# TensorE takes the one-hot chunks of an edge ordering one step behind VectorE, and VectorE compares bf16 numbers

## The chip, the cores and the metric

The kernel runs on one core of a Trainium2 chip. The metric is the device time of one execution in microseconds (us); less is better. TensorE (PE) does the matrix products, VectorE (DVE) and ScalarE (ACT) the elementwise work, GpSimd (POOL) issues the indirect transfers, SyncE (SP) the plain ones.

## The reference, cut to what matters

A graph with 10000 nodes, 10000 edges and 768 numbers per node goes through two blocks of two graph-attention layers each. The edges arrive sorted by `dst`.

```python
def gat_layer(x, W, a_src, a_dst, b, src, dst):
    h = x @ W                                     # 10000 x 768 x 768
    e = leaky_relu((h @ a_src)[src] + (h @ a_dst)[dst], 0.2)
    w = exp(e - segment_max(e, dst)[dst])
    alpha = w / segment_sum(w, dst)[dst]
    return segment_sum(h[src] * alpha[:, None], dst) + b

x = layernorm(x + layer2(relu(layer1(x))))        # with self loops, 1 head
x = layernorm(x + layer4(elu(layer3(x))))         # layer3: 8 heads, no self loops
```

## The kernel before, in words

Nodes are handled in 79 tiles (`NTILE`) of 128 rows. A plan (`make_plan`) writes one sequence of items: 79 items of kind X (the product `x @ W1` of one tile, stored to the table `h1` in memory), a gap of 6 empty steps, then the items of the four layers (A, B, K, C, D). Every engine runs through the same numbered steps `g` and works in each on items near `seq[g]`. Steps 0 to 78 are thus the X stage, and item A, which gathers rows of `h1`, comes only when all of it is stored.

An X step has this shape. TensorE does `product(it, 0)` and `product(it, 1)` (L827): two halves of 384 and 386 columns, each of 6 chunks times 3 matmuls, since each f32 number is split into a high and a low part; 36 matmuls in all. ScalarE makes the high part of the transposed input, `t_hi` (L653), and VectorE the low part, `t_lo` (L887), both for `seq[g + 1]` and into one of two buffers. VectorE moves the two halves of the result out of PSUM into `hrow` (L913): half 1 of item `g - 1` first, then `t_lo`, then half 0 of item `g`. SyncE stores `hrow` and loads the next inputs.

Beside that the X stage works out an order of the nodes by degree, in `sort_steps(g)`, which VectorE and TensorE call at the end of their step:

- Steps 2 to 9 make two histograms of the edge ends, in 4 chunks of up to 20 edge columns each. VectorE writes `one_b` (L1124, 20 x 128 comparisons per partition: low 7 bits of the node number against the lane numbers) and `one_a` (L1125, 20 x 79 comparisons: its high bits) as bf16, with two buffers that alternate by step, and adds one to `p_hot`. TensorE waits for `p_hot` and does 20 (in each fourth chunk 19) bf16 matmuls of 79 columns (L837), and adds one to `p_hist`. VectorE at step `g` waits for `p_hist` of `g - 3`, so that the buffer that it overwrites has been read.
- Steps 10 to 13 turn the histograms into classes (L1129 to L1139), counts and bases (L1142 to L1173, L843 to L857) and positions (L1178 to L1190). With the positions, GpSimd starts its own chain (L543 to L561): 79 scattered writes of the order, one load of it, 79 and 90 indirect gathers.
- Step 38 turns the order that GpSimd has loaded (L861), step 39 makes the indices of the gathers.

The numbers compared (`lane`, `hi7`, `lo7`) are small integers, at most 127, held as f32.

The queue order of TensorE in a step is written out by hand:

```python
product(it, 0)
nxt = item(g + 2)
if nxt is not None and "turn" in nxt.no:
    turn(nxt)
if mine:
    product(it, 1)
sort_steps(g)
```

Of the kernel before, what the change touches and what calls it, by code (L numbers as in the profile page):

```python
# [16 lines left out]
BF16 = mybir.dt.bfloat16  # L17
# [5 lines left out]
P = 128  # L23
# [51 lines left out]
NTILE = 79  # L75
# [204 lines left out]
def fast_path(nc, net, ext, sem, out):  # L280
# [13 lines left out]
    with ExitStack() as ctx:  # L294
# [39 lines left out]
        with ExitStack() as early:  # L334
            def pb(name, shape, dt=F32):
                return early.enter_context(nc.sbuf_tensor(name, shape, dt))

            ident_i = pb("f_ident_i", [P, P], I32)
            lane_i = pb("lane_i", [P, P], I32)
            lane = pb("lane", [P, P])  # L340
            absent = pb("absent", [P, NTILE])
            before_bf = pb("before_bf", [P, P], BF16)
            before_f = pb("before_f", [P, P])
            ones_bf = pb("ones_bf", [P, P], BF16)
            ones_f = pb("ones_f", [P, P])
            low_row = pb("low_row", [1, 5])
            high_row = pb("high_row", [1, NR + 1])
            edge_i = pb("edges_i", [P, 3, NTILE], I32)
            edge_f = pb("edges_f", [P, 2, NTILE])
            hi7_i = pb("hi7_i", [P, 2, NTILE], I32)  # L350
            lo7_i = pb("lo7_i", [P, 2, NTILE], I32)
            hi7 = pb("hi7", [P, 2, NTILE])
            lo7 = pb("lo7", [P, 2, NTILE])
            where_f = pb("where_f", [P, NTILE])
            where_i = pb("where_i", [P, NTILE], I32)
            falls = pb("f_falls", [P, NTILE])
            worst = pb("f_worst", [P, 4])
            one_a = [pb(f"one_a{i}", [P, 20, NTILE], BF16) for i in range(2)]
            one_b = [pb(f"one_b{i}", [P, 20, P], BF16) for i in range(2)]
            degree = pb("in_deg", [P, NTILE])  # L360
            source = pb("source", [P, NTILE])
            code = pb("code", [P, NTILE])
            classes = pb("classes", [P, BLK, NTILE], BF16)
            tall = pb("tall", [NTILE, BLK])
            cum = pb("cum", [P, CLS])
            inner_base = pb("inner_base", [NTILE, BLK])
            gap = pb("filler", [P, 4])
            diag = pb("base_diag", [NTILE, BLK, NTILE])
            placed = pb("placed", [P, CLS, NTILE])
            pos_f = pb("pos_f", [P, NTILE])  # L370
            late = pb("late", [P, NTILE])
            pos_w = pb("pos_wide", [P, NTILE + 1], I32)
            pos_i = pb("pos_i", [P, NTILE], I32)
            facts = pb("facts", [P, NTILE, 3], I32)
            node_i = pb("node_id_i", [P, NTILE], I32)
            pair = pb("pair", [P, NTILE, 2], I32)
            order_i = pb("order_i", [NTILE, 3 * P], I32)
            order_f = pb("order_f", [NTILE, P, 3])
            at_f = pb("at_f", [P, NTILE])
            deg_f = pb("deg_f", [P, NTILE])  # L380
            take_f = pb("take_f", [P, NCOL])
            take_i = pb("take_i", [P, NCOL], I32)
            zero_row = pb("zero_row", [1, RW])
# [9 lines left out]
        s = {n: sem("f_" + n) for n in names}  # L393
# [392 lines left out]
        def tensor_program(pe):  # L786
# [42 lines left out]
                ins.then_inc(s["prod"], 2 if it.narrow else 1)  # L829

            def sort_steps(g):
                if 2 <= g <= 9:
                    j, c = divmod(g - 2, 4)
                    pe.wait_ge(s["p_hot"], g - 1)
                    o = psum[:, 4, 0:NTILE] if j == 0 else psum[:, 7, 0:NTILE]
                    for k in range(20 * c, min(NTILE, 20 * c + 20)):
                        ins = nc.tensor.matmul(o, one_b[g % 2][:, k - 20 * c, :], one_a[g % 2][:, k - 20 * c, :],  # L837
                                               start=(k == 0), stop=(k == NTILE - 1))
                    ins.then_inc(s["p_hist"], 1)
                if g == 10:  # L840
                    pe.wait_ge(s["p_class"], 1)
                    for c in range(BLK):
                        ins = nc.tensor.matmul(psum[0:NTILE, 5, c:c + 1], classes[:, c, :], ones_bf[:, 0:1], start=True, stop=True)  # L843
                    ins.then_inc(s["p_tall"], 1)
                if g == 11:
                    pe.wait_ge(s["p_tallf"], 1)
                    nc.tensor.matmul(psum[0:NTILE, 5, 32:32 + BLK], before_f[0:NTILE, 0:NTILE], tall[:, :], start=True, stop=True)
                    nc.tensor.matmul(psum[:, 5, 64:64 + BLK], ones_f[0:NTILE, :], tall[:, :], start=True, stop=True).then_inc(s["p_base"], 1)
                if g == 12:
                    pe.wait_ge(s["p_diag"], 1)  # L850
                    for i, bank in enumerate((6, 7, 4)):
                        o = psum[:, bank, 0:PB * NTILE]
                        nc.tensor.matmul(o, before_bf[:, :], classes[:, PB * i:PB * i + PB, :].rearrange("p c a -> p (c a)"), start=True, stop=False)
                        ins = nc.tensor.matmul(o, ones_f[0:NTILE, :], diag[:, PB * i:PB * i + PB, :].rearrange("p c a -> p (c a)"), start=False, stop=True)
                    ins.then_inc(s["p_place"], 1)
                    pe.wait_ge(s["p_viol"], 1)
                    nc.tensor.matmul(psum[:, 5, 96:97], ones_f[:, :], worst[:, 3:4], start=True, stop=True).then_inc(s["p_flag"], 1)  # L857
                if g == 38:
                    pe.wait_ge(s["p_loadf"], 1)
                    for j in range(3):  # L860
                        ins = nc.tensor.transpose(psum[:, 4, j * P:j * P + NTILE], order_f[:, :, j], ident[0:NTILE, 0:NTILE])  # L861
                    ins.then_inc(s["p_idx"], 1)
# [17 lines left out]
        def vector_program(dve):  # L880
# [215 lines left out]
            def sort_steps(g):  # L1096
                if g == 1:
# [15 lines left out]
                    for j, i in enumerate((0, 2)):  # L1113
                        nc.vector.tensor_scalar(hi7_i[:, j, :], edge_i[:, i, :], 7, None, ALU.arith_shift_right)
                        ins = nc.vector.tensor_scalar(lo7_i[:, j, :], edge_i[:, i, :], P - 1, None, ALU.bitwise_and)
# [3 lines left out]
                if 2 <= g <= 9:  # L1119
                    j, c = divmod(g - 2, 4)  # L1120
                    k0, k1 = 20 * c, min(NTILE, 20 * c + 20)
                    if g > 3:
# [1 line left out]
                    nc.vector.tensor_tensor(one_b[g % 2][:, 0:k1 - k0, :], bcast(lo7[:, j, k0:k1], 2, P), bcast(lane[:, :], 1, k1 - k0), ALU.is_equal)  # L1124
                    nc.vector.tensor_tensor(one_a[g % 2][:, 0:k1 - k0, :], bcast(hi7[:, j, k0:k1], 2, NTILE), bcast(lane[:, 0:NTILE], 1, k1 - k0),  # L1125
                                            ALU.is_equal).then_inc(s["p_hot"], 1)
                if g == 10:
                    dve.wait_ge(s["p_hist"], 8)
                    link("p_dve", nc.vector.tensor_scalar(degree[:, :], psum[:, 4, 0:NTILE], float(NR), None, ALU.min))  # L1129
                    nc.vector.tensor_copy(classes[:, CLS, :], degree[:, :])  # L1130
                    nc.vector.tensor_scalar(source[:, :], psum[:, 7, 0:NTILE], 1.0, None, ALU.min)
                    link("p_dve", nc.vector.scalar_tensor_tensor(out=code[:, :], in0=degree[:, :], scalar=2.0, in1=absent[:, :], op0=ALU.mult, op1=ALU.add))
                    link("p_dve", nc.vector.scalar_tensor_tensor(out=source[:, :], in0=degree[:, :], scalar=5.0, in1=source[:, :], op0=ALU.is_ge, op1=ALU.max))
                    link("p_dve", nc.vector.tensor_tensor(code[:, :], code[:, :], source[:, :], ALU.add))
                    for c in range(CLS):
                        ins = nc.vector.tensor_scalar(classes[:, c, :], code[:, :], float(CODES[c]), None, ALU.is_equal)
                    ins.then_inc(s["p_class"], 1)
                    nc.vector.tensor_reduce(worst[:, 1:2], psum[:, 4, 0:NTILE], AX.X, ALU.max)
                    nc.vector.tensor_copy(edge_f[:, :, :], edge_i[:, 0:2, :])  # L1139
                if g == 11:  # L1140
                    dve.wait_ge(s["p_tall"], 1)
                    nc.vector.tensor_copy(tall[:, :], psum[0:NTILE, 5, 0:BLK]).then_inc(s["p_tallf"], 1)  # L1142
                    link("p_dve", nc.vector.scalar_tensor_tensor(out=where_f[:, :], in0=lo7[:, 1, :], scalar=float(NTILE + 1), in1=hi7[:, 1, :],
# [5 lines left out]
                    link("p_dve", nc.vector.tensor_scalar(worst[:, 1:2], worst[:, 1:2], float(NR), None, ALU.is_gt))  # L1149
                    link("p_dve", nc.vector.tensor_tensor(worst[:, 0:1], worst[:, 0:1], worst[:, 1:2], ALU.add))  # L1150
                    link("p_dve", nc.vector.memset(worst[:, 1:4], 0.0))
                if g == 12:
                    dve.wait_ge(s["p_base"], 1)
                    link("p_dve", nc.vector.tensor_reduce(gap[:, 0:1], psum[:, 5, 64:68], AX.X, ALU.add))
                    link("p_dve", nc.vector.tensor_scalar(gap[:, 1:2], gap[:, 0:1], -1.0, float(SRC0), ALU.mult, ALU.add))
# [15 lines left out]
                    link("p_dve", nc.vector.tensor_tensor(worst[0:1, 2:3], worst[0:1, 2:3], low_row[:, 4:5], ALU.add))  # L1171
                    link("p_dve", nc.vector.tensor_tensor(worst[:, 2:3], worst[:, 2:3], worst[:, 1:2], ALU.add))
                    nc.vector.tensor_tensor(worst[:, 3:4], worst[:, 2:3], worst[:, 0:1], ALU.add).then_inc(s["p_viol"], 1)  # L1173
                if g == 13:
                    dve.wait_ge(s["p_place"], 1)
                    for i, bank in enumerate((6, 7, 4)):
                        n = PB if i < 2 else PB - 1
                        ins = nc.vector.tensor_tensor(placed[:, PB * i:PB * i + n, :], classes[:, PB * i:PB * i + n, :],  # L1178
                                                      psum[:, bank, 0:n * NTILE].rearrange("p (c a) -> p c a", a=NTILE), ALU.mult)
# [16 lines left out]
                if g == 39:  # L1196
# [5 lines left out]
                    for r, (l, u) in enumerate(SPANS):  # L1202
                        ins = nc.vector.tensor_scalar(placed[:, r, l:u], at_f[:, l:u], float(r), None, ALU.add)
# [24 lines left out]
            for g in range(-1, hi_step):  # L1228
# [45 lines left out]
                if g in plan.split:  # L1274
                    w, c = plan.split[g]
# [1029 lines left out]
```

## Time and profile before

| | |
|---|---|
| median of 3 runs | 2213.35 us (2211.69 to 2215.48) |
| profiled execution | 2215.3 us, span 2213.6 us |
| TensorE busy | 1770.8 us (80%), mean granted clock 0.889 |
| VectorE busy | 1522.6 us (69%) |
| GpSimd busy | 866.2 us (39%) |
| ScalarE busy | 746.5 us (34%) |

The span is the time that the profiler shows between the first and the last instruction. The busy share of TensorE counts a matmul until its modelled end, so it says whether TensorE had work, not how fast that went. The granted clock of a stretch is 1.00 at 2.4 GHz and 0.50 at 1.2 GHz. The X stage takes the first 575 us of the span, its steps 2 to 13 those from 43 to 156 us.

### The profile page before, as it was taken

The page shows a single profiled execution, that of the slowest core. Times are in us where ns is not written, and L with a number is a line of the kernel's source. Part 1 is how long each engine was busy: PE and PEld are TensorE (multiplying, and loading weights), DVE is VectorE, ACT ScalarE, POOL GpSimd, SP SyncE. Part 2 cuts the span into 40 slices and gives each one's busy share as a digit, 9 for nine tenths or more (in the row PEclk, how much of TensorE's full clock was granted, in tenths as well). Part 3 has the DMA queues.
Part 4 walks back from the last instruction along what each step waited for, and adds up shares of the span by engine and source line. Part 5 has one row for each costly group of instructions (what it writes and reads, how often), then busy time and mean ns, then how long its engine had stood idle before and what let it go on. Part 6 is the DMA issues. An engine that isn't in the chain of part 4 may idle for free.

```text
span 2213.6 us, 29747 instructions
## 1 busy us (share of the span) xinstructions
PE 1770.8 (80%) x10226; PEld 1747.9 (79%) x10226; DVE 1522.6 (69%) x3495; ACT 746.5 (34%) x1920; POOL 866.2 (39%) x845
## 2 busy tenths in 40 slices
PE   5889999999898999999999997997427799850000
PEld 4779999999898999999999997997427799750000
DVE  5564443333259987754268987898888889966996
ACT  1001111111111111111137774666654233344664
POOL 0007776770324442430005444333444332126673
PEclk9899999999998999999999998998668899855555
DMA  4327743444556775764258888998785555439995
GB/s 148 90 79 151 146 125 125 128 129 123 195 192 218 245 227 172 222 206 134 79 151 302 284 308 285 318 320 285 239 290 193 152 184 164 129 116 317 345 355 206
DMA packets 133161, 446.92 MB, mean 202 GB/s; under 512 B 26053, under 2 KB 26070, under 8 KB 133002
## 3 DMA queue, kind: packets, MB, share of 16 engines
q0 software_dynamic: 54944, 231.30, 33.8%
q1 hardware_dynamic: 77050, 210.90, 28.9%
q10 hardware_dynamic: 1008, 2.75, 0.3%
q8 instruction: 82, 1.34, 0.3%
q14 instruction: 77, 0.63, 0.1%
HBM read 299.06 MB, written 145.80 MB: 201 GB/s over the span
## 4 chain that ended last, share of the span: by engine, by line
PE 62%; DVE 22%; issue 4%; ACT 4%; DMA 3%; POOL 3%; DVEq 0%; ACTq 0%; POOLq 0%
PE psum L827 57%; DVE acc L1031 4%; PE psum L804 4%; POOL ring L568 2%; DVE acc L1029 2%; DVE st L1038 2%; DVE ring L1013 1%; DVE st L1039 1%; DVE t_lo L896 1%; DVE one_b L1124 1%; DMA ring<-h,pairs 1%; DVE hrow L913 1%; DVE xone L1057 1%; ACT xone L744 1%; DMA ring<-h,idx_h 1%
## 5 line engine op out<-in xcount | busy, mean ns | idle before, releaser
L827 PE MATMUL psum<-w_hi,t_hi 128*128 128x384 f32 (+3 forms) x2988 | 1042.0, 349 | 77.2 <-DVE t_lo L896 43.8
L827 PE MATMUL psum<-w_lo,t_hi 128*128 128x384 f32 (+3 forms) x2988 | 1025.5, 343 | 0.0
L827 PE MATMUL psum<-w_hi,t_lo 128*128 128x384 f32 (+3 forms) x2988 | 1022.7, 342 | 0.0
L827 PEld LDWEIGHTS psum<-w_hi,t_hi 128*128 128x128 f32 x2988 | 583.1, 195 | 83.0 <-DVE t_lo L896 46.2
L827 PEld LDWEIGHTS psum<-w_lo,t_hi 128*128 128x128 f32 x2988 | 583.6, 195 | 0.0
L827 PEld LDWEIGHTS psum<-w_hi,t_lo 128*128 128x128 f32 x2988 | 583.6, 195 | 0.0
L913 DVE TENSOR_TENSOR hrow<-psum,bias 128x384 f32<-128x384 f32 x382 | 210.9, 556 | 462.3 <-PE psum L827 459.6
L657 ACT ACTIVATE t_hi<-psum 128x384 fp32r<-128x384 f32 x356 | 154.9, 487 | 572.0 <-PE psum L827 547.7
L1031 DVE SCALAR_TENSOR_TENSOR acc<-ring,al,acc 128x768 f32<-128x768 f32 x219 | 223.4, 1020 | 7.7
L568 POOL DMA_INDIRECT ring<-h,pairs x180 | 189.2, 1051 | 86.9 <-issue 59.4
L653 ACT CAST t_hi<-xrow 128x768 fp32r<-128x768 f32 x79 | 66.0, 836 | 461.3 <-PE psum L827 461.3
L605 POOL DMA_INDIRECT xrow<-in_xp,perm x79 | 75.0, 950 | 343.2 <-DVE acc L1031 160.6
L579 POOL DMA_INDIRECT ring<-h,perm x79 | 79.2, 1002 | 316.0 <-DVE acc L1031 189.8
L804 PE MATMUL psum<-f_ident,xone 128*128 128x128 f32 x594 | 90.8, 294 | 96.7 <-DVE xone L1057 71.8
L804 PEld LDWEIGHTS psum<-f_ident,xone 128*128 128x128 f32 x594 | 76.4, 152 | 103.8 <-issue 100.9
L568 POOL DMA_INDIRECT ring<-h,idx_q x79 | 85.8, 1087 | 165.9 <-DVE acc L1017 114.4
L744 ACT ACTIVATE xone<-acc,rs 128x768 f32<-128x768 f32 x130 | 133.3, 1025 | 16.9 <-DMA out<-xone,perm_out 13.4
L568 POOL DMA_INDIRECT ring<-h,idx_h x90 | 104.1, 1156 | 63.0 <-DMA h<-hrow 30.5
L896 DVE TENSOR_TENSOR t_lo<-psum,t_hi 128x384 fp32r<-128x384 f32 x198 | 100.5, 549 | 28.7 <-ACT t_hi L657 28.2
L560 POOL DMA_INDIRECT pairs<-edge_ends,take_i x90 | 87.1, 968 | 30.9 <-issue 27.1
L887 DVE TENSOR_TENSOR t_lo<-xrow,t_hi 128x768 fp32r<-128x768 f32 x79 | 75.6, 957 | 24.5 <-ACT t_hi L653 24.5
L546 POOL DMA_INDIRECT order<-facts,pos_i x79 | 82.5, 1044 | 24.1 <-issue 24.1
(181 smaller groups left out, 1779.4 us busy)
## 6 DMA issues: line engine op xcount, KB each, us to landing
h<-hrow SPq DMA_DIRECT2D x190, 385.0 KB, 4.0
ring<-h SPq DMA_DIRECT2D x79, 385.0 KB, 6.2
xrow<-in_xt SPq DMA_DIRECT2D x76, 384.0 KB, 3.9
x<-xone SPq DMA_DIRECT2D x51, 384.0 KB, 5.6
xrow<-x SPq DMA_DIRECT2D x51, 384.0 KB, 6.4
h<-hrow SPq DMA_DIRECT2D x50, 388.0 KB, 4.9
raw<-in_L_gnn_W SPq DMA_DIRECT2D x18, 384.0 KB, 6.0
ring<-h,pairs POOLq DMA_INDIRECT x180, 6.4
```

Source lines behind the costliest of these rows:

```text
L546: nc.gpsimd.indirect_dma_start(out=net.perm_t[:, :], out_offset=bass.IndirectOffsetOnAxis(ap=pos_i[:, a:a + 1], axis=0), in_=facts[:, a, : ...
L560: nc.gpsimd.indirect_dma_start(out=pairs[:, k, :], out_offset=None, in_=net.pair_t[:, :], in_offset=bass.IndirectOffsetOnAxis(ap=take_i[:, ...
L568: nc.gpsimd.indirect_dma_start(out=ring[:, slot, 0:w], out_offset=None, in_=table[:, :], in_offset=bass.IndirectOffsetOnAxis(ap=ids(col), ...
L579: nc.gpsimd.indirect_dma_start(out=ring[:, slot, 0:D + 2], out_offset=None, in_=net.h1[:, :], in_offset=bass.IndirectOffsetOnAxis(ap=perm[ ...
L657: nc.scalar.activation(t_hi[q % 2][:, 3 * h:3 * h + 3, :], turned(it.buf["turn"], h), ACT.Relu if it.kind == "A" else ACT.Copy).then_inc(s ...
L744: nc.scalar.activation(xone[it.buf["x1"]][:, :], acc[it.buf["agg"]][:, :], ACT.Identity, bias=r[:, 6:7], scale=r[:, 5:6]).then_inc(s["x1"], 1)
L804: ins = nc.tensor.transpose(ps_t[b][:, k // 3, (k % 3) * P:(k % 3 + 1) * P], x[:, k * P:(k + 1) * P], ident[:, :])
L827: ins = nc.tensor.matmul(ps_h[q % 2][:, half, c0:c1], a_[q % 2][:, k, :], b_[i][:, k, half * HC + c0:half * HC + c1], start=start, stop=stop)
L887: nc.vector.tensor_tensor(t_lo[q % 2][:, :, :], xrow[it.buf["xr"]][:, :].rearrange("p (k n) -> p k n", n=P), t_hi[q % 2][:, :, :].bitcast( ...
L896: nc.vector.tensor_tensor(o, x, y, ALU.subtract).then_inc(s["lo"], 1)
L913: nc.vector.tensor_tensor(h[:, half * HC:half * HC + n], p[:, half, 0:n], b[:, half * HC:half * HC + n], ALU.add).then_inc(s["evac_dve"], 1)
L1031: ins = nc.vector.scalar_tensor_tensor(out=o[:, :], in0=row(i), scalar=a[:, i:i + 1], in1=o[:, :], op0=ALU.mult, op1=ALU.add)
```

## The change

TensorE does each chunk of the histograms one step later than VectorE makes it: VectorE still compares in steps 2 to 9, TensorE multiplies in steps 3 to 10, after both halves of that step's product. All that follows the histograms, on both engines, moves one step back: steps 10 to 13 become 11 to 14. Steps 38 and 39 stay. Apart from that `lane`, `hi7` and `lo7` are held as bf16. The wait of VectorE for `p_hist` and the two buffers stay as they are.

```diff
-            lane = pb("lane", [P, P])
+            lane = pb("lane", [P, P], BF16)
...
-            hi7 = pb("hi7", [P, 2, NTILE])
-            lo7 = pb("lo7", [P, 2, NTILE])
+            hi7 = pb("hi7", [P, 2, NTILE], BF16)
+            lo7 = pb("lo7", [P, 2, NTILE], BF16)
...
             def sort_steps(g):
-                if 2 <= g <= 9:
-                    j, c = divmod(g - 2, 4)
-                    pe.wait_ge(s["p_hot"], g - 1)
+                if 3 <= g <= 10:
+                    j, c = divmod(g - 3, 4)
+                    pe.wait_ge(s["p_hot"], g - 2)
                     o = psum[:, 4, 0:NTILE] if j == 0 else psum[:, 7, 0:NTILE]
                     for k in range(20 * c, min(NTILE, 20 * c + 20)):
-                        ins = nc.tensor.matmul(o, one_b[g % 2][:, k - 20 * c, :], one_a[g % 2][:, k - 20 * c, :],
+                        ins = nc.tensor.matmul(o, one_b[(g - 1) % 2][:, k - 20 * c, :], one_a[(g - 1) % 2][:, k - 20 * c, :],
                                                start=(k == 0), stop=(k == NTILE - 1))
                     ins.then_inc(s["p_hist"], 1)
-                if g == 10:
+                if g == 11:
                     pe.wait_ge(s["p_class"], 1)
...
-                if g == 11:
+                if g == 12:
                     pe.wait_ge(s["p_tallf"], 1)
...
-                if g == 12:
+                if g == 13:
                     pe.wait_ge(s["p_diag"], 1)
...
-                if g == 10:
+                if g == 11:
                     dve.wait_ge(s["p_hist"], 8)
...
-                if g == 13:
+                if g == 14:
                     dve.wait_ge(s["p_place"], 1)
```

The lines down to `p_diag` are TensorE's, the last two hunks VectorE's, whose two steps between them move in the same way.

## Rows read from the trace of the kernel before

**Rows 1.** The page: granted clock in 40 slices, chain by engine.

```profile
PEclk9899999999998999999999998998668899855555
...
PE 62%; DVE 22%; issue 4%; ACT 4%; DMA 3%; POOL 3%; DVEq 0%; ACTq 0%; POOLq 0%
```

**Rows 2.** Busy time by windows: stretch, PE, PEld, DVE, ACT, POOL, granted clock, DMA, GB/s.

```profile
400.00:500.00 100.00, 100.00 (x573) 100.00 (x572) 32.52 (x48) 13.38 (x16) 75.51 (x79) 1.00 0.46 124
```

**Rows 3.** The chain that ended last, in step 3: start us, us, what.

```profile
51.73 0.94 PE psum L837 x20
52.67 4.78 PE psum L827 x18
...
57.55 0.56 DVE hrow L913
58.11 2.73 DVE one_b L1124
60.84 1.73 DVE one_a L1125
...
62.61 0.94 PE psum L837 x20
```

**Rows 4.** Groups by form from 46.6 to 128.4 us: busy us, mean ns | idle before.

```profile
L827 PE MATMUL psum<-w_hi,t_hi 128*128 128x384 f32 x48 | 20.1, 419 | 0.0
...
L827 PE MATMUL psum<-w_hi,t_hi 128*128 128x386 f32 x49 | 16.6, 338 | 0.0
...
L837 PE MATMUL psum<-one_a,one_b 128*128 128x79 bf16 x158 | 8.5, 216 | 15.6 <-DVE one_a L1125 15.6
```

**Rows 5.** Timeline of VectorE behind the comparisons of step 3.

```profile
62.94 0.95 DVE L887 TENSOR_TENSOR t_lo<-xrow,t_hi 128x768 fp32r<-128x768 f32 x1
```

**Rows 6.** Timeline of TensorE: the last matmul of the product of step 2.

```profile
49.40 0.34 PE L827 MATMUL psum<-w_hi,t_lo 128*128 128x386 f32 x1
```

**Rows 7.** The chain: a chunk of 19, what follows the last chunk, step 38.

```profile
84.11 0.90 PE psum L837 x19
...
125.12 3.25 PE psum L827 x18
...
321.61 0.31 PE psum L861 x3
```

**Rows 8.** Timeline of VectorE: the move out of the last product of the X stage.

```profile
574.54 0.56 DVE L913 TENSOR_TENSOR hrow<-psum,bias 128x386 f32<-128x386 f32 x1 [2.54 <-PE psum L827]
```

**Rows 9.** Windows of 4 us; columns as in Rows 2.

```profile
52.00:56.00 4.00, 4.00 (x31) 4.00 (x28) 1.01 (x2) 0.00 (x0) 0.00 (x0) 0.65 0.66 195
...
116.00:120.00 4.00, 4.00 (x26) 4.00 (x25) 1.04 (x3) 0.00 (x0) 0.00 (x0) 1.00 0.70 197
```

**Rows 10.** Timeline of TensorE in the stage of item A: short transposes between products.

```profile
598.16 0.82 PE L804 MATMUL psum<-f_ident,ring 128*128 128x128 f32 x6
598.73 0.42 PE L827 MATMUL psum<-w_hi,t_hi 128*128 128x386 f32 x1
598.99 0.34 PE L827 MATMUL psum<-w_lo,t_hi 128*128 128x386 f32 x1
```

**Rows 11.** Timeline of GpSimd: first and last instructions of its ordering chain, first of item A.

```profile
166.71 0.59 POOL L543 DMA_DIRECT2D positions<-pos_wide  x1 [164.15 <-DVE pos_wide L1186]
...
277.99 0.60 POOL L549 DMA_DIRECT2D order_i<-order  x1 [4.12 <-DMA order<-facts,pos_i]
...
498.35 0.94 POOL L560 DMA_INDIRECT pairs<-edge_ends,take_i  x1 [0.30 <-issue]
579.70 0.94 POOL L579 DMA_INDIRECT ring<-h,perm  x1 [80.41 <-DMA h<-hrow]
```

**Rows 12.** Other VectorE work on mixed or scattered operands, up to 300 us: busy us, mean ns.

```profile
L1181 DVE TENSOR_REDUCE pos_f<-placed 128x79 f32<-128x1343 f32 x1 | 2.6, 2597 | 0.0
...
L1178 DVE TENSOR_TENSOR placed<-classes,psum 128x474 f32<-128x474 bf16 (+1 forms) x3 | 1.7, 613 | 0.0
```

**Rows 13.** The chain: the first two of six f32 matmuls of step 12.

```profile
150.10 1.58 PE psum L854 x2
```

More of the change, by code:

```diff
@@ L1139, in sort_steps @@
                     nc.vector.tensor_copy(edge_f[:, :, :], edge_i[:, 0:2, :])
-                if g == 11:
+                if g == 12:
                     dve.wait_ge(s["p_tall"], 1)
@@ L1151, in sort_steps @@
                     link("p_dve", nc.vector.memset(worst[:, 1:4], 0.0))
-                if g == 12:
+                if g == 13:
                     dve.wait_ge(s["p_base"], 1)
```

## The prediction

> **What bounds the kernel now.** I read the page first, then windows of the X stage, the chain, the groups, and timelines of single steps. TensorE carries 62% of the chain, VectorE 22% [rows 1]. In the undisturbed X stage TensorE is busy in every microsecond at granted clock 1.00, and VectorE for only a third of the time [rows 2]. So there the matmuls set the time, and a step's length is got from them: step 38 ends its transposes at 321.61 + 0.31 = 321.92 us [rows 7], and the products of the 40 steps from 39 to 78 are through by about 574.5 [rows 8]; (574.5 - 321.9) / 40 = 6.31 us for a step of 36 matmuls.
>
> In steps 2 to 9 it is otherwise. Here the chain alternates: half 0 of the product (TensorE), move out 0.56, `one_b` 2.73, `one_a` 1.73 (VectorE), the 20 histogram matmuls 0.94 (TensorE), and half 0 of the next product [rows 3]. From chunk to chunk that takes 62.61 - 51.73 = 10.88 us, against 6.31 + 0.94 = 7.25 of work. Only half 1 of the product, 18 matmuls or 3.17 us, lies beside VectorE's 5.02 + 0.1 us. The rest is a wait: TensorE waits for `one_a` 8 times, 15.6 us together [rows 4]. It also loses clock: the matmuls of half 0 show a mean of 419 ns where those of half 1 show 338 [rows 4]; the windows show a granted clock of 0.65 right behind a wait, that is mostly the 1.2 GHz level, while behind a later wait of the same kind it stays 1.00 [rows 9].
>
> **How much there is to win.** The last matmul of step 2's product starts at 49.40 and gives way 0.17 us later, at 49.57 [rows 6]. The product of step 10 starts at 125.12 [rows 7]. Between them lie 7 products (steps 3 to 9) and 8 chunks. At full clock a chunk of 20 takes 0.94 [rows 3] and one of 19 takes 0.90 [rows 7], so 6 x 0.94 + 2 x 0.90 = 7.4 us; the products take 7 x 6.31 = 44.2. Together 51.6 of 125.12 - 49.57 = 75.6 us. The surplus is 24.0 us: 15.6 of waits, and by difference 8.4 of low clock.
>
> **TensorE one step behind.** The matmuls are the same in number, shape and order. The chunk of step g is now wanted at the end of step g + 1, and its comparisons end in step g, so TensorE finds it ready if VectorE keeps up. TensorE's step becomes 6.31 + 0.93 = 7.24 us, eight of them 57.9, from 49.57 to 107.5, where the product of step 11 begins. Now the product of step 10 begins at 125.12 and that of step 11 at least 6.31 later. The difference per tile of products is again 125.12 + 6.31 - 107.5 = 24 us (rounded).
>
> Does VectorE keep up? Its round in a step, if it never waits: from the move of half 0 at 57.55 to the end of `t_lo` at 62.94 + 0.95 = 63.89, so 6.34 us [rows 3, 5], plus some 0.1 for the semaphore from TensorE. That is 0.8 us less than TensorE's 7.24. VectorE ends its comparisons about 1.0 us into TensorE's next step (3.17 + 0.1 + 0.56 + 4.46 - 7.24), moves half 1, makes `t_lo` by 2.5 us, and waits until 3.2 for the next half 0. `t_lo` is wanted by TensorE only at 7.24, the cleared PSUM half later still. `t_hi` of ScalarE comes right behind the end of the previous half 1. The store and load that SyncE issues behind the move of half 1 go out some 1.5 us late relative to TensorE, and have most of a step and three steps, respectively; in the rows before they land in 4 to 6 us. VectorE's wait for `p_hist` of g - 3 is for a chunk that TensorE now does at the end of step g - 1, and VectorE asks after half 0 of step g: met already. So the cover of VectorE's 4.46 us is the whole next product; if it were gone, the 15.6 us would come back.
>
> **The moved steps.** Steps 11 to 14 have the same operations as 10 to 13 had, against the same product beside them, so their waits stay: VectorE does no sorting in step 10, but steps 11 to 14 begin from the same state. I cost the move at nothing in itself. The six f32 matmuls of the bases take 0.79 each in the chain [rows 13] at the low level; whether the clock falls there again is chance, which I put at 3 us either way. The move delays GpSimd's chain by one step of 6.31 us, and the 24 us gained bring it forward, so it starts some 18 us earlier. It is not on the path: the order is loaded at about 278 and wanted at the end of step 38 at 321.6, a slack of some 40 us that becomes 34 [rows 7, 11]; its last gather is issued at 498.35, and item A starts at 579.70 behind the last store of the X stage [rows 11], a slack of 80 that becomes 74. Behind item A nothing hangs on absolute time; all of it moves forward with the X stage. No DMA is added, and in SP's queue none changes its place.
>
> **bf16 numbers.** VectorE's comparisons (8 of `one_b`, 8 of `one_a`) take about 1.07 ns per element now: 2.73 us for 2560 [rows 3]. No row shows one with bf16 inputs. Below, half of that: VectorE would have 2.2 us more slack, worth 0 behind TensorE's 7.24. Above, the product of a bf16 and an f32 operand at L1178 takes 613 ns for 448 elements on average, 1.37 ns each with its fixed part [rows 12]: the pair would take 4140 x 1.37 = 5.7 us, VectorE's round 7.7, and the loss would be 8 x 0.4 = 3.5 us. I take no change, nearest to the row of the very same instruction, thus 0 in the sum. The casts that make the three tensors are 3 short instructions ahead of step 2 in VectorE's slack.
>
> On this the Trainium skill speaks against the second half of the change: "Vector Engine (DVE) Microarchitecture Reference", section 5.1, has two results per cycle for two 2-byte sources with unit steps, but measured a source that repeats one element 16 times at one result per cycle, and here `lo7` and `hi7` are repeated 128 and 79 times. By it the comparisons stay at 4.46 us, by the general rule of that page they would fall to some 2.2 (an estimate: half of 4.46); no row here shows either, and behind TensorE the sum is 24 by both.
>
> **The sum.** 15.6 + 8.4 = 24.0 us less. Against the profiled execution: 2215.3 - 24.0 = 2191.3, a span of 2189.6. That execution lay 1.95 above the median of the runs; from the median, 2213.35 - 24.0 = 2189.4.
>
> **Rivals.**
> *The clock keeps dipping.* The dips stand behind each histogram chunk as well as behind a wait, and it may be the short matmuls (47 ns each) that do it. Then only the waits go: 2213.35 - 15.6 = 2197.7. For it: dips in most of the steps. Against: in item A's stage six short transposes stand between products without a wait ahead, and the matmuls behind them take 420 and then 340 ns, which is full clock [rows 10]; and some chunks pass without a dip even now [rows 9]. "TensorE: Matmul & The Clock Gate" of the Trainium skill, section "A second HAM failure mode", tells of small idle gaps between groups of matmuls that make the clock go back and forth; by it this rival gains, while the rows of item A, where groups change every half step, speak against.
> *VectorE becomes the bound.* If the comparisons with bf16 cost what the scattered reduction L1181 costs, 2597 / 1343 = 1.93 ns per element [rows 12], the pair takes 8.0 us and VectorE's round 6.44 + 3.55 = 10.0; eight steps lose 8 x 2.75 = 22 us, and the time is about 2211. From a pair of 5.3 us on, some of the gain is lost. Against: that row reads with a long stride, these do not.
> *Slower.* TensorE works without a pause, and the clock stays at 1.2 GHz in steps 3 to 10. A matmul of a product is then spaced by twice 0.175, a product takes 12.6 us and a chunk about 1.9: eight steps 116 against 57.9, and the time is 2189.4 + 58 = 2247. The end is later than now if the low level holds for over 24 / 58 = 41% of the stage. Against: hundreds of microseconds without a pause at 1.00 [rows 2].
> *The gain is given back.* GpSimd's chain or the stores would set the start of item A. That needs 74 us of slack to be gone; I give it almost nothing.
>
> **Numbers.** The full gain 0.77, the clock dips 0.13, VectorE bound 0.04, slower 0.03, the rest (given back, a wait that I overlook) 0.03. The likeliest gives 2189.4. Its own range is 2184 to 2195: 3 us for the clock in the moved steps, 3.5 for the comparisons, and 2 for the spread of the runs. For 8 in 10 I go to the clock rival, 2197.7 and a bit: 2183 to 2200. A measurement of this kernel tells about 0.2% (4.4 us) from no change; the first two cases and half of the third are faster by more. Faster 0.93, within 0.2% 0.03, slower 0.04.
>
> **What would show it.** In the profile after: the chunks L837 start right behind a product, with next to no idle time put down to `one_a`; the eight steps take about 7.2 us each, with L913 half 0 the only place where VectorE waits; the granted clock in 50 to 105 us is near 1.00; the product of step 11 starts near 107.5; L543 of GpSimd starts near 149 (before 166.71); the last move of the X stage is near 550.5 (before 574.54), and item A follows at about 556. The comparisons keep their 2.8 and 1.8 us. Wrong would be: VectorE without idle time in these steps, 384-column matmuls still near 420 ns, or a wait ahead of item A that has grown.

## The result and the profile after

The changed kernel takes 2192.01 us (median of 4 runs, 2190.50 to 2193.26), the kernel before 2212.52 us beside it (4 runs, 2211.24 to 2215.48). The ratio is 0.9904, with a 95% interval of 0.9892 to 0.9916: 21 us less, between 19 and 24. The forecast was 2189.4 us, 24.0 less, in a range of 2183 to 2200.

The profiled execution took 2190.5 us with a span of 2188.9, which is 24.7 us less span than before. That pair flatters the change a little: the profiled execution of before was among the longest of its kernel, that of after the shortest of its own.

The page, with the same two lines as in [rows 1]:

```profile
PEclk9999999999999999999999998998668899855555
...
PE 65%; DVE 21%; ACT 5%; issue 4%; DMA 3%; POOL 1%; DVEq 0%; ACTq 0%; POOLq 0%
```

The third digit, which covers 111 to 166 us before and 109 to 164 after, and the fourth are alike; the second, 8 before, is 9 now. The chain through the ordering's steps tells more (start us, us, what; compare [rows 3]):

```profile
39.92 15.80 PE psum L827 x90
55.72 0.78 PE psum L837 x20
56.50 6.39 PE psum L827 x36
62.89 0.78 PE psum L837 x20
...
105.89 0.74 PE psum L837 x19
106.63 3.24 PE psum L827 x18
...
131.01 0.57 PE psum L853
131.59 1.58 PE psum L854 x2
```

Nothing of VectorE stands in it from step 3 to 10: product and chunk follow each other on TensorE alone, 62.89 - 55.72 = 7.17 us from chunk to chunk where it was 10.88. The product of step 11 begins at 106.63. The bases' matmuls of step 13 still stand behind VectorE and still take 0.79 each, as in [rows 13].

The groups by form from 49.6 to 108 us, as in [rows 4]:

```profile
L827 PE MATMUL psum<-w_hi,t_hi 128*128 128x384 f32 x50 | 17.5, 350 | 0.0
...
L1124 DVE TENSOR_TENSOR one_b<-lo,lane 128x2560 bf16<-128x2560 bf16 x6 | 16.9, 2815 | 0.0
...
L827 PE MATMUL psum<-w_hi,t_hi 128*128 128x386 f32 x48 | 16.2, 338 | 0.0
...
L1125 DVE TENSOR_TENSOR one_a<-hi,lane 128x1580 bf16<-128x1580 bf16 x6 | 10.8, 1798 | 0.0
...
L837 PE MATMUL psum<-one_a,one_b 128*128 128x79 bf16 x158 | 7.4, 201 | 0.0
```

The 384-column matmuls went from 419 to 350 ns, and the idle time before the chunks from 15.6 to 0. VectorE's comparisons read bf16 now and take as long as before, 2815 and 1798 ns against 2814 and 1797. The windows show no dip, that is no stretch below a granted clock of 1.00, from 50 to 105 us (columns as in [rows 2]):

```profile
50.00:105.00 55.00, 55.00 (x420) 53.89 (x419) 47.16 (x39) 6.12 (x8) 0.00 (x0) 1.00 0.47 129
```

VectorE's timeline, its first round of the stage (in step 2) and what follows the comparisons of step 3, to be laid beside [rows 5]:

```profile
46.34 0.56 DVE L913 TENSOR_TENSOR hrow<-psum,bias 128x384 f32<-128x384 f32 x1 [0.50 <-PE psum L827]
...
58.05 0.95 DVE L887 TENSOR_TENSOR t_lo<-xrow,t_hi 128x768 fp32r<-128x768 f32 x1
59.83 0.56 DVE L913 TENSOR_TENSOR hrow<-psum,bias 128x384 f32<-128x384 f32 x1 [0.84 <-PE psum L827]
```

It waits 0.84 us for half 0 of step 4; from 49 to 108 us it waits 8.8 us for TensorE in 8 places. GpSimd's ordering chain and item A, with [rows 11] as their partners:

```profile
148.38 0.60 POOL L543 DMA_DIRECT2D positions<-pos_wide  x1 [145.81 <-DVE pos_wide L1186]
...
482.42 0.95 POOL L560 DMA_INDIRECT pairs<-edge_ends,take_i  x1 [0.30 <-issue]
554.81 0.94 POOL L579 DMA_INDIRECT ring<-h,perm  x1 [71.44 <-DMA h<-hrow]
```

The chain starts 18.3 us earlier, ends 72 us ahead of item A, and item A starts 24.9 us earlier. From there to the end it is 2213.6 - 579.70 = 1633.9 us before and 2188.9 - 554.81 = 1634.1 after: nothing is given back.

### The profile page after: what moved, and what is told of

It is laid out like the page before. It is cut to its first block, busy times and chain, and to the rows that moved or that the text cites. A ratio compares the mean times of both kernels' runs of the same rounds, so it can differ in the third digit from the quotient of the medians.

```text
span 2188.9 us, 29747 instructions
## 1 busy us (share of the span) xinstructions
PE 1762.2 (81%) x10226; PEld 1740.5 (80%) x10226; DVE 1522.3 (70%) x3495; ACT 746.5 (34%) x1920; POOL 868.2 (40%) x845
## 3 DMA queue, kind: packets, MB, share of 16 engines
q1 hardware_dynamic: 77050, 210.90, 29.3%
q10 hardware_dynamic: 1008, 2.75, 0.3%
## 4 chain that ended last, share of the span: by engine, by line
PE 65%; DVE 21%; ACT 5%; issue 4%; DMA 3%; POOL 1%; DVEq 0%; ACTq 0%; POOLq 0%
PE psum L827 60%; DVE acc L1031 5%; PE psum L804 4%; DVE acc L1029 2%; DVE st L1038 2%; DVE st L1039 1%; DVE ring L1013 1%; DVE t_lo L896 1%; ACT xone L744 1%; POOL ring L568 1%; DVE xone L1057 1%; DVE acc L1017 1%; DVE mv L1041 1%; DVE al L974 1%; ACT rs L708 1%
```

## The experiments

All of them were timed beside the kernel before, in two groups. Its median was 2213.43 us beside the first group (the lag alone, bf16 alone, the filled wait, `one_a` twice) and 2214.06 us beside the second (`one_b` twice, unit steps, the bases).

**The lag alone.** The changed kernel with f32 numbers:

```diff
-            lane = pb("lane", [P, P], BF16)
+            lane = pb("lane", [P, P])
...
-            hi7 = pb("hi7", [P, 2, NTILE], BF16)
-            lo7 = pb("lo7", [P, 2, NTILE], BF16)
+            hi7 = pb("hi7", [P, 2, NTILE])
+            lo7 = pb("lo7", [P, 2, NTILE])
```

> The changed kernel with lane, hi7 and lo7 back at f32; the one-step lag stays. Theory (TensorE sets the step of 7.17 us, bf16 is worth nothing): the same as the changed kernel, ratio to before 0.990, some 21 us less; comparisons 2.8 and 1.8 us as in both kernels. Rival (the bf16 numbers bring part of the gain): a ratio nearer to 1, 0.993 or more.

Measured: ratio 0.9898 (0.9883 to 0.9913), median 2191.71 us. The eight chunks stand 7.15 to 7.19 us apart, in the changed kernel 7.13 to 7.18. Within what these runs resolve (3 us), the lag is the whole change.

**bf16 alone.** The three tensors in bf16 in the kernel before.

> The kernel before with the three tensors in bf16 and no lag. Here the comparisons lie open: 4.46 us of each step minus what half 1 of the product covers. Theory (same rate with bf16, since one source repeats an element): comparisons 2.8 and 1.8 us, ratio 1.000 within 0.1%. Rival (two results per cycle): a pair of 2.3 us, no wait for one_a left, 15 to 24 us less. Its X stage is also a second look at how often the clock dips in the old order: 5 to 8 of 8 chunks.

Measured: ratio 1.0002 (0.9993 to 1.0011). The groups of VectorE show 2815 and 1798 ns, and TensorE waits 15.6 us again. Here the comparisons lie open, so a faster one would have shown. The clock dips as before: the seven halves 0 behind the chunks take 29.3 us in the chain in both kernels, against 7 x 3.25 = 22.8 at full clock.

```profile
50.98 1.02 PE psum L837 x20
52.00 4.70 PE psum L827 x18
...
72.70 0.94 PE psum L837 x20
73.63 3.26 PE psum L827 x18
```

That is the chain of this kernel: a chunk with a dip behind it (4.70 us for 18 matmuls) and one without (3.26). Five of the eight dip.

**The wait filled with work.** In the kernel before, TensorE does 10 more matmuls before each wait. Their result, in an unused PSUM bank, is read by nobody.

```diff
+                    for _ in range(10):
+                        nc.tensor.matmul(psum[:, 6, 0:HC], w_hi[0][:, 0, 0:P], w_hi[0][:, 0, 0:HC], start=True, stop=True)
                     pe.wait_ge(s["p_hot"], g - 1)
```

> The kernel before, in which TensorE does 10 matmuls of 384 columns into an unused PSUM bank before each wait for one_a in steps 2 to 9 (extra work whose result nobody reads; 1.75 us of the 1.95 us wait). The wait in time stays, the idleness goes. Theory (the idle time brings the clock down): no dips, the granted clock 1.00 in 50 to 125 us, and some 8 us less than before (ratio 0.996). Rival (the histogram's short matmuls bring it down): the dips stay and the time is that of before, 1.000, or a little more.

Measured: ratio 0.9961 (0.9947 to 0.9974), 8.5 us less by the medians, and in the chain the product of step 10 begins at 116.62 where it began at 125.12:

```profile
50.81 0.94 PE psum L839 x20
...
60.15 0.94 PE psum L839 x20
...
116.62 3.25 PE psum L827 x18
```

That is 8.5 us again, but 0.9 of it lies ahead of the first chunk, at 50.81 here and at 51.73 before. From the first chunk on 7.6 us are gained. The dips of the kernel before add up to nearly the same in its chain: its seven halves 0 take 6.5 us more than at full clock, and three of its chunks (1.40, 0.99 and 1.47 us) 1.0 more. More work makes the kernel faster. The windows of this kernel:

```profile
50.00:125.00 75.00, 72.84 (x541) 69.98 (x540) 50.93 (x66) 6.69 (x8) 0.00 (x0) 1.00 0.34 95
```

No dip is left, with the short matmuls of the histogram all in place. At this pace it is not these that bring the clock down, and the term of the clock is measured apart from that of the waits: 7.6 us, where the prediction had 8.4.

**VectorE past its slack.** The changed kernel, with `one_a` written twice in each of the eight steps, the same values over the first:

```diff
+                    link("p_dve", nc.vector.tensor_tensor(one_a[g % 2][:, 0:k1 - k0, :], bcast(hi7[:, j, k0:k1], 2, NTILE),
+                                                          bcast(lane[:, 0:NTILE], 1, k1 - k0), ALU.is_equal))
                     nc.vector.tensor_tensor(one_a[g % 2][:, 0:k1 - k0, :], bcast(hi7[:, j, k0:k1], 2, NTILE), bcast(lane[:, 0:NTILE], 1, k1 - k0),
                                             ALU.is_equal).then_inc(s["p_hot"], 1)
```

> The changed kernel, in which VectorE writes one_a twice in each of the 8 steps, the second time over the first: 1.72 us more per step. Theory (VectorE has 0.8 us of slack per step): its round of 6.34 + 1.72 + 0.1 = 8.2 us passes TensorE's 7.17, so 8 x 1.0 = 8 us later than the changed kernel, ratio 0.994 (some 13 us less than before), with VectorE never waiting in these steps. Rival (VectorE's slack is larger than said, or the buffers absorb it): no loss against the changed kernel, 0.990.

Measured: ratio 0.9906 (0.9891 to 0.9921), median 2193.37 us. The expected loss of 8 us (ratio 0.994) missed. The rival's 0.990 lies inside the interval, so the times alone do not tell a small loss from none; the trace does. VectorE's round is what was said, with no idle time in it; from its timeline, 62.19 - 54.11 = 8.08 us:

```profile
54.11 0.55 DVE L913 TENSOR_TENSOR hrow<-psum,bias 128x384 f32<-128x384 f32 x1
...
62.19 0.55 DVE L913 TENSOR_TENSOR hrow<-psum,bias 128x384 f32<-128x384 f32 x1
```

But in its chain the product of step 11 begins only 3.64 us after the 106.63 of the changed kernel, or 3.97 us when it is counted from the first chunk (55.39 here, 55.72 there), not 8 x 0.91 = 7.3:

```profile
55.39 0.78 PE psum L837 x20
...
110.27 3.46 PE psum L827 x18
```

Item A starts at 558.30, 3.5 us later. VectorE is 0.9 us later in each round, and TensorE notices only when what it needs next is not there. Its own timeline shows which that is, at step 6 to 7:

```profile
84.97 0.94 PE L837 MATMUL psum<-one_a,one_b 128*128 128x79 bf16 x20 [0.16 <-DVE one_a L1127]
86.30 0.44 PE L827 MATMUL psum<-w_hi,t_hi 128*128 128x384 f32 x1 [0.39 <-DVE t_lo L887]
```

Not only the chunk is late, but `t_lo` of the next product too. So the stage had about 3.3 us of credit (7.3 less 3.97) that is used once. To see whether it is a credit or a slack that each step has anew, VectorE's load was raised further.

**Further past it.** `one_b` written twice in place of `one_a`, in the same manner.

```diff
+                    link("p_dve", nc.vector.tensor_tensor(one_b[g % 2][:, 0:k1 - k0, :], bcast(lo7[:, j, k0:k1], 2, P),
+                                                          bcast(lane[:, :], 1, k1 - k0), ALU.is_equal))
```

> The changed kernel, in which VectorE writes one_b twice in each of the 8 steps: 2.73 us more per step, a round of 9.07 us against TensorE's 7.17. With one_a twice (8.07 per round) the stage ended 3.6 us late, not 8 x 0.9 = 7.2. Theory (the lag gives VectorE a credit once, of about 3.6 us, beside 0.8 us per step): 8 x 1.9 - 3.6 = 11.6 us later than the changed kernel, ratio 0.996. Rival (each step has more slack than worked out, and the loss per step is half of the round's excess): 15.2 / 2 = 7.6 us later, 0.994.

Measured: ratio 0.9946 (0.9932 to 0.9959), median 2201.12 us, 9.1 us above the changed kernel. In the chain the product of step 11 begins 12.15 us later; VectorE's round, 64.60 - 55.49, is 9.11 us:

```profile
109.92 8.12 PE psum L827 x36
118.05 0.74 PE psum L837 x19
118.78 3.31 PE psum L827 x18
...
143.59 0.80 PE psum L854 x2
144.38 0.20 PE psum L853
144.58 1.29 PE psum L854 x2
...
146.27 1.58 PE psum L854 x2
```

The excess is 8 x 1.94 = 15.5 us, less 12.15: a credit of 3.4, beside 3.3 with the smaller load. The stage speaks for the credit (11.6 was expected) and against half the loss per step (7.6). One dip came back: the product of step 10 takes 8.12 us, behind waits of 1.21 us for `one_a` and 0.40 for `t_lo`. It costs next to nothing, since `t_lo` for step 11 ends only at 117.68 + 0.95 = 118.63. The run times lie between the two. Part of the distance is in the last lines: here the bases' matmuls began at the full clock (0.40 each) and fell to 0.79 on the way, and item A starts 565.51 - 554.81 = 10.7 us later than in the changed kernel, no longer 12.15.

**Comparisons with unit steps.** The kernel before with bf16, no lag, and the axes of the one-hot chunks exchanged, so that no operand repeats an element in its innermost run:

```diff
-            one_b = [pb(f"one_b{i}", [P, 20, P], BF16) for i in range(2)]
+            one_b = [pb(f"one_b{i}", [P, P, 20], BF16) for i in range(2)]
+            lane_x = pb("lane_x", [P, P, 20], BF16)
...
+                    link("p_dve", nc.vector.tensor_copy(lane_x[:, :, :], bcast(lane[:, :], 2, 20)))
...
-                    nc.vector.tensor_tensor(one_b[g % 2][:, 0:k1 - k0, :], bcast(lo7[:, j, k0:k1], 2, P), bcast(lane[:, :], 1, k1 - k0), ALU.is_equal)
+                    nc.vector.tensor_tensor(one_b[g % 2][:, :, 0:k1 - k0], bcast(lo7[:, j, k0:k1], 1, P), lane_x[:, :, 0:k1 - k0], ALU.is_equal)
```

and the same for `one_a`; TensorE reads `one_b[:, :, k]`.

> The kernel before, no lag, bf16 numbers, and the comparisons laid out so that every operand has unit step innermost: one_a and one_b are [lane, chunk column] and the lane numbers are written out once, 20 times each (one more instruction of about 2.7 us in step 1). Theory (only the repeated element kept the bf16 comparisons at one result per cycle): pair of about 2.4 us in place of 4.46, ready before half 1 of the product ends, no wait for one_a, a step of 7.2 us; about the time of the changed kernel, 0.990 to 0.991. What could spoil it: TensorE reads the chunks with a step of 20 elements, which may slow its loads. Rival (bf16 is never faster here): pair stays at 4.4 us, ratio 1.000 or more.

Measured: ratio 0.9998 (0.9989 to 1.0007). The groups by form:

```profile
L838 PE MATMUL psum<-one_a,one_b 128*128 128x79 bf16 x158 | 24.8, 328 | 0.9 <-DVE one_a L1127 0.8
L838 PEld LDWEIGHTS psum<-one_a,one_b 128*128 128x128 bf16 x158 | 22.1, 148 | 3.0 <-DVE one_a L1127 2.9
...
L1126 DVE TENSOR_TENSOR one_b<-lo,lane_x 128x2560 bf16<-128x2560 bf16 x6 | 9.3, 1547 | 0.0
L1127 DVE TENSOR_TENSOR one_a<-hi,lane_x 128x1580 bf16<-128x1580 bf16 x6 | 6.1, 1012 | 0.0
```

The comparisons do take little more than half the time, 1547 and 1012 ns, and the wait is all but gone (0.8 us, ahead of the first chunk). The time went to TensorE: it reads both operands of the chunk with a step of 20 elements, and a chunk takes 3.1 us where it took 0.94. Eight times 2.2 is 17 us, which eats what the waits gave. The clock still dips, which the next section takes up.

**The bases one step behind too.** The changed kernel, in which the six place matmuls (L853, L854, with their wait for `p_diag`) move to step 14 and VectorE's place step to 15:

```diff
-                if g == 13:
+                if g == 14:
                     pe.wait_ge(s["p_diag"], 1)
...
-                if g == 14:
+                if g == 15:
                     dve.wait_ge(s["p_place"], 1)
```

> The changed kernel, in which TensorE also takes the bases one step behind: the six matmuls of the place sums (wait for p_diag) in step 14 in place of 13, VectorE's place step in 15 in place of 14. Theory (the same wait and the same loss of clock as in the histograms): the wait of 3.2 us before the place matmuls goes, they run at 0.4 in place of 0.79 us each, and the product behind them at 6.3 in place of 8.1: 3.2 + 3 + 1.8 = 8 us less than the changed kernel, ratio to before 0.987. Rival (the f32 place matmuls lower the clock themselves, or VectorE's step 15 is too long): 3 us or less, 0.989.

Measured: ratio 0.9863 (0.9847 to 0.9879), median 2183.36 us, 8.6 less than the changed kernel. The two intervals against before do not overlap, so this is the fastest of the kernels here. Its chain:

```profile
121.11 12.70 PE psum L827 x72
133.81 0.22 PE psum L853
134.03 0.80 PE psum L854 x2
...
136.94 28.17 PE psum L827 x160
```

Two products in one go, no wait, and the place matmuls at half of what they took, 0.40 each. Item A starts at 546.43, 8.4 us earlier than in the changed kernel. So it was not these f32 matmuls that made the loss of clock in the bases: they run at full clock when no wait stands ahead.

## Why the prediction was right, point by point

**The bound and the surplus.** The stage from step 2's product to step 11's was worked out as 57.9 us; it is 106.63 - 49.33 = 57.3 (49.33 is 55.72 less a product of 6.39). The step was taken as 7.24 and is 7.17. In the chain a chunk right behind a product takes 0.78 us where it took 0.94 behind a wait, and the product behind it takes 6.39 where 6.31 was worked out; together that is 0.08 less per step.

**Waits and clock, 15.6 and 8.4.** The idle time of 15.6 us went to 0 in the groups, and the dips went too; the rival in which the clock keeps dipping (2197.7) fell with them. The two sizes were each a little off. With the waits filled and no dip, a step of the old order takes 60.15 - 50.81 = 9.34 us, which is 2.17 more than the 7.17 of the new one; with a little less at the two chunks of 19, the eight waits are worth some 17 us, and the dips 7.6. The sum of the two stays near 24.0 not by luck but because 8.4 was got as the remainder: what is missing in the one term stands in the other.

**VectorE keeps up.** Its slack of 0.8 us per step is 0.84 in the timeline. That part holds. What the prediction had wrong stands with the rival "VectorE becomes the bound": "from a pair of 5.3 us on, some of the gain is lost", and eight steps of 2.75 us as its price. The runs with more comparisons show that a late VectorE first uses up 3.3 to 3.4 us, once for the stage, and only then holds TensorE. The pair with `one_a` twice takes 6.2 us and cost 4.0 us in the stage, not 7.3. The 22 us of that rival would have been about 18.6. Where the credit comes from was worked out only afterwards, from the timelines. VectorE's eight rounds begin with its move of half 0 in step 2, at 46.34, and TensorE's eight steps with the product of step 3, at 49.33: VectorE starts 3.0 us ahead. And two of its rounds make chunks of 19 columns and are 0.3 us shorter, so that 8 times the full round counts 0.6 too much. That is 3.6 together, of which the handing over takes 0.1 to 0.2, and it fits both loads.

**bf16 at nothing.** Right in the sum, and right in the duration. Of the two rules weighed, the one of the Trainium skill for a repeated element ("Vector Engine (DVE) Microarchitecture Reference", section 5.1) is what the traces show. Its measurement was of an element repeated 16 times. Here, with elements repeated 128 and 79 times, bf16 comparisons take as long as f32 ones, and each further element costs (2815 - 1798) / 980 = 1.04 ns; with unit steps in every operand it costs (1547 - 1012) / 980 = 0.55 ns, about half.

**The moved steps and GpSimd.** L543 at 148.38 (149 forecast), the last move of the X stage at 549.86 (550.5), item A at 554.81 (556). Nothing grew ahead of item A.

**The size.** 24.0 us was forecast, 24.7 lies between the two profiles, and 21 (19 to 24) between the run times, so the forecast lies at the upper end of what was measured. Some of the distance is the choice of the profiled execution: the profiles of bf16 alone and of the lag alone, which are the same pair of orders, have item A at 577.45 and 555.54, 21.9 us apart. Behind the chunks, bf16 alone lost less clock in the bases' step than the kernel before did: its six place matmuls, with L853, take 4.3 us against 6.1. The prediction had put 3 us either way on that. The rest is not settled.

**What brings the clock down.** The prediction left open whether the waits or the short matmuls do it. With the waits filled, 8 of 8 chunks pass at 1.00; with the lag too. So in the old order the waits are needed for the dips. They are not the only way: with comparisons at unit steps TensorE waits once, 0.77 us ahead of the first chunk, and four of its eight steps still show a dip, with no wait ahead of any of them, as in these lines of the chain and two windows of 4 us.

```profile
68.58 2.97 PE psum L838 x20
71.54 7.87 PE psum L828 x36
```

```profile
72.00:76.00 4.00, 4.00 (x16) 4.00 (x16) 0.00 (x0) 0.00 (x0) 0.00 (x0) 0.61 0.42 88
...
92.00:96.00 4.00, 4.00 (x16) 4.00 (x15) 0.00 (x0) 0.00 (x0) 0.00 (x0) 0.57 0.33 91
```

Ahead of each lies a chunk of about 3 us, in which a matmul of 79 columns comes every 156 ns in place of every 47. Whether it is these slowly spaced chunks that bring the clock down there was not tried by itself and stays open.

## What to carry to other kernels

If two engines hand each other work inside a step, and the giver has time within the step, let the taker work one step behind: here this needed no more buffers, since two already alternated, and it gave back the whole wait. The short waits of TensorE cost more than their length, since the clock falls behind them: here nearly half as much again (7.6 us beside some 17). Before an engine's operations are made faster, look whether they are open: in the new order VectorE waits 0.84 us in each step, so a faster comparison should be worth nothing (not run), and the layout that gives it cost the reader of its result, in the old order, as much as it saved. The same pattern one stage on gave another 8.6 us for two changed step numbers.

## What the runs showed that was not expected

- TensorE reading both operands with a step of 20 bf16 elements: 3.1 us per chunk of 20 matmuls (79 columns), against 0.94 with unit step; the load of the weights takes 148 ns against 98 to 108.
- Waits of some 2 us, 8 in a row with 7 to 9 us of work between, brought the clock down behind five of them in each of two executions, and not behind the same ones: a dip costs about 1.5 us. Of the twelve waits of 2.00 us in the two traces ten have a dip behind them, of the four of 1.8 us (ahead of the chunks of 19) none.
- Ten added matmuls before each wait made the kernel 8.5 us faster by the medians.
